# Attention and mixture of experts on one core: the engines' loops replaced by straight lines of steps

## The diff under test

`for_all_steps` keeps one Python loop over all the steps; every step of every stage is written out with an integer number, and there is no loop of the engine any more. The bodies of the steps are untouched.

```diff
-def for_all_steps(engine, batches, depth, step, unroll=2):
-
-
-    peeled = 2 * unroll
-    for i in range(peeled):
-        step(Batch(0, i, batches, unroll))
-    with engine.Fori(peeled // unroll, batches // unroll - 1) as turn:
-        for u in range(unroll):
-            step(Batch(turn, u, batches, unroll))
-    for i in range(batches - unroll, batches + depth):
+def for_all_steps(batches, depth, step, unroll=2):
+
+    for i in range(batches + depth):
         step(Batch(0, i, batches, unroll))
...
-            for_all_steps(pe, BATCHES, LEAD + 4, step, 8)
+            for_all_steps(BATCHES, LEAD + 4, step, 8)
...
-            for_all_steps(pe, TILES, 3, tile_step, TURN)
+            for_all_steps(TILES, 3, tile_step, TURN)
...
-            for_all_steps(pe, BATCHES, 4, last_step, 4)
+            for_all_steps(BATCHES, 4, last_step, 4)
```

More of the change, by code:

```diff
@@ L411, in step @@
                     load_experts(i.number - BATCHES - 3)
-            for_all_steps(sp, BATCHES, LEAD + 2, step, 8)
+            for_all_steps(BATCHES, LEAD + 2, step, 8)
             for n in range(2):
@@ L430, in tile_step @@
                              ).then_inc(xe_in[i.slot4], 16)
-            for_all_steps(sp, TILES, 0, tile_step, 4)
+            for_all_steps(TILES, 0, tile_step, 4)
             def last_step(i):
@@ L442, in last_step @@
                     sp.dma_start(rows(out, o), total[o.slot][:]).then_inc(total_out[o.slot], 16)
-            for_all_steps(sp, BATCHES, 5, last_step, 4)
+            for_all_steps(BATCHES, 5, last_step, 4)
             for n in range(2):
@@ L527, in step @@
                     norm_pow(w, ve2, mv2, S["ve2_done"], S["norm_kept"], S["rstd2_done"])
-            for_all_steps(pool, BATCHES, LEAD + 5, step, 8)
+            for_all_steps(BATCHES, LEAD + 5, step, 8)
             pool.wait_ge(S["table"], TABLE_STEPS + STAIR_STEPS)
@@ L569, in last_step @@
                         ap=gather_row[i.slot4][:, k:k + 1], axis=0)).then_inc(signal[i.slot4], 16)
-            for_all_steps(pool, BATCHES, 0, last_step, 4)
+            for_all_steps(BATCHES, 0, last_step, 4)
         @block.scalar
@@ L644, in step @@
                                  ACT.Copy).then_inc(S["norm_kept"], 1)
-            for_all_steps(act, BATCHES, LEAD + 3, step, 8)
+            for_all_steps(BATCHES, LEAD + 3, step, 8)
             def tile_step(i):
@@ L661, in tile_step @@
                     act.dma_start(rows(ys_dram, y), ye[y.slot][:]).then_inc(ye_out[y.slot], 16)
-            for_all_steps(act, TILES, 4, tile_step, 4)
+            for_all_steps(TILES, 4, tile_step, 4)
             act.wait_ge(S["gate_done"], 5)
@@ L692, in last_step @@
                     copy(xn3_t[i.slot][:], pe_xe[i.slot]).then_inc(S["xn3_kept"], 1)
-            for_all_steps(act, BATCHES, 3, last_step, 4)
+            for_all_steps(BATCHES, 3, last_step, 4)
         @block.vector
@@ L882, in step @@
                                            ALU.add, ALU.subtract).then_inc(S["lo_done"], 1)
-            for_all_steps(dve, BATCHES, LEAD + 4, step, 8)
+            for_all_steps(BATCHES, LEAD + 4, step, 8)
             def link(instruction):
@@ L994, in tile_step @@
                     v.tensor_copy(ye[d.slot][:], pe_y[d.slot]).then_inc(S["ye_done"], 1)
-            for_all_steps(dve, TILES, 3, tile_step, 4)
+            for_all_steps(TILES, 3, tile_step, 4)
             def last_step(i):
@@ L1032, in last_step @@
                                     ).then_inc(S["both_done"], 1)
-            for_all_steps(dve, BATCHES, 4, last_step, 4)
+            for_all_steps(BATCHES, 4, last_step, 4)
         @block.tensor
```

## The program it belongs to

```python
def xattn(q, k, v):                       # q = layernorm(x), k = v = context
    wq, wk, wv = heads(q @ wq_w.T + wq_b), heads(k @ wk_w.T + wk_b), heads(v @ wv_w.T + wv_b)
    probs = softmax(einsum('bthd,bshd->bhts', wq, wk) / sqrt(16))
    return merge(einsum('bhts,bshd->bthd', probs, wv)) @ wo_w.T + wo_b

def ffn(x):
    values, indices = top_k(sigmoid(x @ gate_w + gate_b), k=2)
    values = values / sum(values)
    mlp = lambda x, wg, wu, wd: (silu(x @ wg) * (x @ wu)) @ wd
    return x + mlp(x, shared...) + sum_of_2(values * mlp(x, experts[indices]...))

x = x + xattn(layernorm(x), ctx, ctx)
out = x + ffn(layernorm(x))
```

## Baseline

| what | before |
|---|---|
| time, median of 3 runs | 2020.99 us |
| the profiled execution, its own time | 2025.77 us |
| its span in the profile | 2023.9 us |
| instructions | 67238 |
| TensorE matmuls busy | 1811.9 us (90%) |
| VectorE busy | 1565.9 us (77%) |
| ScalarE busy | 1041.4 us (51%) |
| GpSimd busy | 925.0 us (46%) |
| instruction queues, moved | 2.31 MB and 0.85 MB |
| chain of waits: TensorE, issue, GpSimd | 60%, 18%, 10% |

### Profiler output for the unedited kernel

The page is one execution under the profiler, slowest core; times in us unless marked ns, Lnnn a source line. Parts: engine busy times, 40 slices in busy tenths (PEclk is TensorE's granted clock), DMA queues, the critical chain, the costliest instruction groups (busy, mean ns, idle before and its releaser), DMA issues.

```text
span 2023.9 us, 67238 instructions
## 1 busy us (share of the span) xinstructions
PE 1811.9 (90%) x17573; PEld 1284.6 (63%) x17574; DVE 1565.9 (77%) x6269; ACT 1041.4 (51%) x2593; POOL 925.0 (46%) x1507
## 2 busy tenths in 40 slices
PE   6999999999999999999999689999999997777776
PEld 3666666666666666666666467777777774444444
DVE  4898898898889889888998765666666666777777
ACT  2555565565556556555665423333333336666665
POOL 2354455454545455445555575000000007888887
PEclk8999999999999999999999989999999999999999
DMA  6765665665566566656665634444444445666666
GB/s 189 194 188 169 176 179 165 177 182 169 165 172 178 164 177 184 170 164 177 179 189 149 205 120 142 145 143 143 145 145 145 143 148 167 194 196 198 196 197 180
DMA packets 255129, 344.51 MB, mean 170 GB/s; under 512 B 36387, under 2 KB 222116, under 8 KB 246692
## 3 DMA queue, kind: packets, MB, share of 16 engines
q1 hardware_dynamic: 191140, 238.53, 41.4%
q0 software_dynamic: 24576, 67.14, 11.7%
q10 hardware_dynamic: 39168, 35.67, 5.1%
HBM read 194.40 MB, written 146.80 MB: 169 GB/s over the span
## 4 chain that ended last, share of the span: by engine, by line
PE 60%; issue 18%; POOL 10%; DVE 7%; DMA 2%; ACT 1%; POOLq 1%; DVEq 0%; ACTq 0%; SPq 0%
PE b L1043 30%; PE ps_s L1043 19%; POOL q_room L568 6%; DVE neg_max L767 4%; PE ps_s L1212 3%; PE b L1121 2%; POOL gather_row L554 1%; PE b L1224 1%; POOL expert_in L492 1%; PE b L1085 1%; ACT qk_hi L633 1%; PE ps_s L1116 1%; PE b L1107 1%; PE b L1112 1%; DMA expert_in<-xn,slot_int 1%
## 5 line engine op out<-in xcount | busy, mean ns | idle before, releaser
L767 DVE TENSOR_REDUCE neg_max<-ps_s 128x8 f32<-128x1024 f32 x256 | 300.3, 1214 | 39.6 <-PE ps_s L1043 39.6
L479 POOL TENSOR_TENSOR mv<-ve,minus_half 128x1 f32<-128x1 f32 x256 | 142.9, 558 | 406.1 <-DVE ve L737 406.1
L492 POOL DMA_INDIRECT expert_in<-xn,slot_int x256 | 259.1, 1012 | 77.4 <-issue 77.0
L1043 PE MATMUL ps_s<-eg_sb,v_room 128*128 x1088 | 284.5, 384 | 1.3 <-DVE v_room L989 0.8
L590 ACT ACTIVATE probs<-ps_s 128x1024 f32<-128x1024 f32 x256 | 248.1, 1021 | 70.3 <-PE ps_s L1043 70.3
L568 POOL DMA_INDIRECT q_room<-expert_out,gather_row x256 | 253.4, 990 | 59.6 <-issue 41.2
L554 POOL COPY gather_row<-out_row 128x2 uint32 (+1 forms) x128 | 29.6, 231 | 432.4 <-DMA expert_out<-k_room 431.8
L982 DVE COPY v_room<-b 128x128 f32<-128x128 f32 x272 | 79.3, 292 | 172.9 <-PE b L1224 172.7
L578 ACT ACTIVATE v_room<-ps_s 128x256 f32<-128x256 f32 x272 | 104.6, 385 | 203.2 <-PE ps_s L1212 201.4
L1043 PEld LDWEIGHTS ps_s<-eg_sb,v_room 128*128 128x128 f32 x1088 | 185.8, 191 | 23.7 <-issue 9.5
L1043 PE MATMUL b<-ed_sb,v_room 128*128 x544 | 165.7, 387 | 0.1
(11 more groups left out here) (167 smaller groups left out, 4126.2 us busy)
## 6 DMA issues: line engine op xcount, KB each, us to landing
v_room<-expert_in SPq DMA_DIRECT2D x272, 128.0 KB, 2.1
expert_out<-k_room ACTq DMA_DIRECT2D x272, 128.0 KB, 1.7
k_room<-halves SPq DMA_DIRECT2D x128, 256.0 KB, 4.1
q_room<-halves SPq DMA_DIRECT2D x128, 256.0 KB
halves<-qk_hi SPq DMA_DIRECT2D x192, 128.0 KB, 1.8
x_sb<-in_x SPq DMA_DIRECT2D x128, 128.0 KB, 2.7
c_t<-in_ctx_t SPq DMA_DIRECT2D x32, 512.0 KB, 4.5
halves<-qk_lo SPq DMA_DIRECT2D x128, 128.0 KB, 1.8
```

Source lines behind the costliest of these rows:

```text
L479: g.tensor_tensor(target[b.slot][:, 2:3], source[b.slot][:], minus_half[:], ALU.pow).then_inc(done, 1)
L492: g.indirect_dma_start(xs_dram[:, :], bass.IndirectOffsetOnAxis(ap=slot_int[b.slot4][:, k:k + 1], axis=0), xn2[b.slot4][:], None).then_inc ...
L767: v.tensor_reduce(neg_max[s.slot][:, pair:pair + 2, :], ps_s[:, pair:pair + 2, :].rearrange("p r (c t) -> p r c t", c=HC), axis=AX.X, op=A ...
L1043: return t.matmul(dst, left, right, start=first, stop=last, skip_group_check=shared)
```

## A guess before measuring

TensorE was taken to pace the attention and expert stages, GpSimd's gathers the last. Removing 52 us from attention and 0 from the others gave 2021 - 52 = 1969 us; the forecast was 1968 us, range 1955 to 1988.

## On the chip

The kernel now needs 3.6% less time.

The changed kernel took 1948.03 us (median of 4 runs, 1944.55 to 1950.15) against 2022.33 us for the kernel before in the same comparison. The ratio is 0.9635, with a 95% interval of 0.9618 to 0.9652. That is about 74 us faster; the two profiled executions differ by 79.2 us in span.

The account below looks back on a forecast made before the run.

Parts of the forecast that it names:

- The turn of the attention loop costs 4.0 us more than straight steps, so 52 us: Attention stage: 874 matmuls take 70.60 us in the loop against 66.60 straight; 13 turns x 4.0 = 52 us should go.
- The expert stage changes by nothing: Expert stage, led by TensorE: eight tiles take 14.59 us straight and 14.57 us in the loop, so 0 us gained.
- The pause of 1 us before the table read belongs to the read alone: Expert stage: TensorE's pause of about 1 us belongs to reading the experts' table, and stays.
- The pause of 2.9 us at each attention turn is TensorE's jump back and its refill: Attention stage: TensorE stands still about 2.9 us a turn (34.5 us over 12), for the jump and instruction refill.
- The matmuls get cheaper by 1.6 us a turn, by the clock: Attention stage: matmuls cost 67.52 us in the loop against 65.93, at granted clock 0.98 instead of 1.00, following the pause.
- The last stage stays: Last stage, paced by GpSimd's gathers: 0.875 us an instruction straight or looped, so 0 us, perhaps a few in favour.
- The way to a slower kernel, five engines starving on a long straight line: Later stages: fetching straight code might pause 2.9 us about 50 times, 145 us, ending near 2114 us; chance of slower 0.04.

## Afterwards

### Why the prediction was wrong

The prediction forecast 1968 us (1955 to 1988), from a gain of about 52 us, all of it in the attention stage. The measured gain was 74 us, and the time, 1948 us, fell below the range.

The main cause of the measured outcome is that two engines no longer jump back in the attention stage. TensorE and VectorE each stopped for about 3 us at the end of every turn of eight steps, 12 times, until a packet of their own instructions had come (one of 16 KB lies inside each of TensorE's taken branches, one of 8 KB inside each stop of VectorE). With the attention steps of both written straight, and every other loop left alone, the kernel took 1969.6 us instead of 2021.0: 51 of the 74 us. Neither alone did this (TensorE's alone 2033.7 us, which is slower; VectorE's alone 2012.6 us), since the two stops lay over each other and either one holds the stage. Some 13 to 15 us more came from TensorE's expert tiles (2006.8 us with those alone straight). The rest, 8 to 10 us, came with the other loops, or only with all of them together; in the traces the stages gave 59, 17 and 3 us.

Point by point:

- **The turn of the attention loop costs 4.0 us more than straight steps, so 52 us.** The step that failed is the straight end of this comparison. The prediction took the stretch from 88.0 to 154.6 us as straight, 66.6 us for 874 matmuls, but TensorE's loop begins at 103.6 us, as the record of the MOVE on the loop's line says. Three quarters of the stretch were the first turn of the loop, without its jump. Really straight steps take 65.8 us (the changed kernel). So a turn cost 4.8 us (70.6 less 65.8), and the missing 0.8 us for each of 13 turns makes 10 us; the last turn has no jump, which takes some 4 us back, and the stage gave 59 us (12 x 4.8 + 0.8 = 58). The missing part sits in two steps of each turn, 8.5 and 8.75 us long where others take 8.22. With TensorE's steps alone straight the second still took 8.75 us; with VectorE's alone straight the two took 8.37 and 8.30; with all engines but TensorE straight, 8.21 both. So VectorE's loop carries over half of it, and those of ScalarE, GpSimd and SyncE the rest.
- **The expert stage changes by nothing.** This failed in the same way, and cost 17 us of the sum, more than the first step did. It compared 14.59 us "straight" (1218.2 to 1232.8 us) with 14.57 us "in the loop", but the loop begins at 1201.8 us, and its jumps stand at 1216.3, 1231.0 and 1245.6 us: both stretches were turns of the loop. Eight tiles now take 14.0 us.
- **The pause of 1 us before the table read belongs to the read alone.** Wrong in part. The branch and the loop's register work stood in front of the read, so that the read itself began late. With TensorE's tiles straight the step went from 2.76 to 2.13 us; the read, of 0.54 us, stays.
- **The pause of 2.9 us at each attention turn is TensorE's jump back and its refill.** The kind was right: the taken branch took 5.1 us, of which the matmuls queued ahead covered some 2, and the one not taken 0.083 us. What was missed is VectorE, whose refill of 2.8 to 3.0 us lay under the same pause. This moved no term of the sum, since the change writes both straight, but with TensorE's steps alone straight the kernel got slower.
- **The matmuls get cheaper by 1.6 us a turn, by the clock.** Right in kind. A pause of 2.33 us at 243.4 us was followed by half clock: from 246.2 to 250.2 us the granted clock was 0.57, so mostly 1.2 GHz (window of the kernel before: length, each engine's busy us, clock):

```profile
246.20:250.20 4.00, 4.00 (x44) 3.03 (x39) 2.70 (x4) 0.98 (x2) 0.00 (x0) 0.57 0.58 170
```

  Such a stretch followed 8 of the 12 pauses, and the turn that the prediction read was one of the eight; the turn before it (170.5 to 240.4 us) has none and took 69.9 us. Over the stage the matmuls took 14 us less after the change (1038.4 to 1024.3), and the time without a matmul fell by 44 us (53.3 to 8.8). The prediction's two parts, 2.9 and 1.6 us a turn, add up to 4.5 and not to its 4.0: by its own rows the time without a matmul grew by 2.4 us (0.67 to 3.08). The sum used 4.0, so this changed nothing.
- **The last stage stays.** Right: 348.3 to 345.3 us, with GpSimd's gathers in front as before.
- **The way to a slower kernel, five engines starving on a long straight line.** It did not happen. The instruction queues moved 3.82 MB, about 64 bytes for each of the 59892 instructions, and they keep up: in a window of 65.8 us in the attention stage TensorE was busy all the time.

### What to carry to other kernels

Before two stretches are compared as "with" and "without" a loop, find the loop's own records (the move that sets its register, its branch) and check which side each stretch is on. A comparison inside one trace is as good as that boundary. When two engines stop at the same moment, the trace may blame only one of them, and a fix of one may bring nothing or less than nothing; so test each alone and the pair. Here the jumps of long bodies (486 and some 1840 instructions) were dear and those of short ones cheap, so look first at the long bodies, and on every engine that the leading one waits for, not on the leading one alone. A short loop can still cost something where its branch and register work stand ahead of something that must be waited for: TensorE's expert loop, with a branch of 0.22 us, cost 0.63 us a turn ahead of its table read.

### What the runs showed of the hardware

- In this kernel a jump back was dear only for a long body. TensorE's attention turn holds about 1840 instructions (965 records of its sequencer, weight loads among them, and 874 matmuls), and its taken branch took 5.1 us; the expert turn, with 163 and 72 matmuls, took 0.22 us. VectorE's attention body of 486 instructions brought a stop of 2.8 to 3.0 us, its expert body of 34 at most 0.34 us. ScalarE's attention body of 211, GpSimd's of 143 and SyncE's of 117 took 0.1 to 0.3 us. Between 235 and 486 instructions nothing was measured.
- Twice the body cost no more a jump: with 16 steps a turn (1918 records of TensorE's sequencer and twice the matmuls), and every other loop straight, the taken branches took 4.4 to 4.7 us, each with one packet of instructions inside.
- The instruction queues agree. This is the view of the DMA queues of the kernel before from 1240 to 1640 us, all within the short loops of the expert stage, with no instruction queue at all, and then that of the kernel after from 1160 to 1560 us, where every instruction is new:

```profile
q1 hardware_dynamic: 31755, 28.92, 25.5%
q10 hardware_dynamic: 31680, 28.85, 20.7%
```

```profile
q1 hardware_dynamic: 32753, 29.83, 25.7%
q10 hardware_dynamic: 32832, 29.90, 21.6%
q8 instruction: 25, 0.41, 0.5%
q14 instruction: 32, 0.26, 0.2%
```

- The attention loop of the kernel before did fetch in each turn: from 170 to 1000 us queue q8 moved 105 packets (16 KB each), nine a turn, and 82 with TensorE's steps straight, when all its instructions are new. So the loop spared it no fetch. The Trainium skill ("Runtime: NRT & Kernel Launch", Instruction fetch mechanics) says that "a taken branch whose target isn't in the current 2-page window forces a DMA fetch of the target page before execution can continue"; by that rule the traces agree, in the stops of the long bodies and in the missing fetches of the short ones. The size of TensorE's store is given there as 2048 instructions too, and a body of about 1840 was fetched anew all the same; for the other engines it gives 512, and VectorE's body of 486 stopped too.
- The Trainium skill ("Advanced Engine Details and Errata", Control Flow Timing) gives about 108 ns for a compare-and-branch. Here, in the attention loop, it took 45 to 63 ns in the median on the other four engines and 83 ns to 5.7 us on TensorE, and for VectorE the cost stands behind the branch, not in it.
- Equal idle time can cost an unequal clock. With its attention steps alone straight TensorE stood still for 5 us less in the attention stage than before, but spent 64.9 us at 1.2 GHz instead of 27.3. In the window around one such wait and behind it, from 461 to 469 us, the granted clock was 0.66. In this kernel the wait falls into the middle of a step, between small transposes, and not ahead of its scores; whether that makes the difference wasn't tried.
